# Layer 1's first half between the halves of layer 2 in every step of an edge pipeline

### What is the reference?

```python
def mish(x):
    return x * jnp.tanh(jax.nn.softplus(x))
src, dst = (edge_index[0], edge_index[1])
edge_feat = jnp.concatenate([x[src], x[dst], edge_attr], axis=-1)
h = mish(edge_feat @ W1 + b1)
messages = mish(h @ W2 + b2)
agg = jax.ops.segment_sum(messages, dst, num_segments=x.shape[0])
```

### What was edited?

TensorE's `step` issues `layer1(s + 2, parity, 0)` right behind the first half of layer 2 in every step that has a layer 1 at all, where it did so only in the first. In the other steps this call stood behind the second half of layer 2 and the sum. VectorE's, ScalarE's and GpSimd's programs are as they were.

```diff
             def step(s, parity, more=True, first=False, second=False):
                 layer2(s, parity, 0, first)
-                if first:
+                if more:
                     layer1(s + 2, parity, 0)
                 if not first and not second:
                     sum_half(s - 1, 1 - parity, 0)
...
                 if second:
                     sum_messages(s - 1, 1 - parity, first=True)
                 if more:
-                    if not first:
-                        layer1(s + 2, parity, 0)
                     layer1(s + 2, parity, 1)
```

### What did one profiled run look like?

The page is one execution under the profiler, slowest core; times in us unless marked ns, Lnnn a source line. Parts: engine busy times, 40 slices in busy tenths (PEclk is TensorE's granted clock), DMA queues, the critical chain, the costliest instruction groups (busy, mean ns, idle before and its releaser), DMA issues.

```text
span 537.6 us, 7479 instructions
## 1 busy us (share of the span) xinstructions
PE 507.3 (94%) x2738; PEld 422.3 (79%) x2738; DVE 431.5 (80%) x659; ACT 405.5 (75%) x466; POOL 182.0 (34%) x165
## 2 busy tenths in 40 slices
PE   4989987989999999999999999999899889999995
PEld 3656766878888888888888888888787678988983
DVE  7867547897988988988988998898887886776555
ACT  6789647798899898998998998989886615664640
POOL 2042377664265365465365356100000013101001
PEclk9999999999999999999999999999999999999998
DMA  8940165542252242242243242206006816997401
GB/s 227 310 94 1 40 184 173 161 148 77 80 158 63 93 156 64 92 156 78 81 152 86 81 144 84 74 1 247 8 0 195 282 61 173 306 307 232 117 1 39
DMA packets 38911, 67.62 MB, mean 126 GB/s; under 512 B 11508, under 2 KB 19992, under 8 KB 38888
## 3 DMA queue, kind: packets, MB, share of 16 engines
q0 software_dynamic: 10912, 35.73, 22.6%
q1 hardware_dynamic: 27976, 31.58, 18.8%
HBM read 65.65 MB, written 1.64 MB: 125 GB/s over the span
## 4 chain that ended last, share of the span: by engine, by line
PE 79%; DVE 10%; ACT 8%; issue 1%; DMA 0%; POOL 0%; DVEq 0%; SPq 0%
PE pc L1012 28%; PE pg L1024 9%; PE pg L1198 8%; PE pb L993 5%; PE pa L993 4%; PE pb L1184 3%; PE pa L1184 3%; PE pb L979 2%; PE pa L979 2%; PE pc L1184 2%; PE pa L877 2%; ACT oh_d L530 1%; DVE t L1414 1%; PE pa L953 1%; PE pb L1076 1%
## 5 line engine op out<-in xcount | busy, mean ns | idle before, releaser
L461 POOL DMA_INDIRECT edge_rows<-xs_rows,idx_rows x60 | 85.7, 1428 | 112.4 <-PE pa L993 89.3
L1012 PE MATMUL pc<-w_hi,h_hi 128*128 128x512 f32 x232 | 91.8, 396 | 3.0 <-DVE h_lo L1434 1.5
L1012 PE MATMUL pc<-w_hi,h_lo 128*128 128x512 f32 x232 | 90.4, 390 | 0.0
L1012 PE MATMUL pc<-w_lo,h_hi 128*128 128x512 f32 x232 | 90.3, 389 | 0.0
L629 ACT ACTIVATE t<-t 128x1024 f32<-128x1024 f32 x62 | 65.6, 1058 | 14.3 <-DVE t L1408 13.4
L461 POOL DMA_INDIRECT edge_rows<-xd_rows,idx_rows x60 | 64.4, 1073 | 19.5 <-issue 17.7
L631 ACT ACTIVATE t<-t 128x1024 f32<-128x1024 f32 x62 | 65.8, 1061 | 2.0
L1012 PEld LDWEIGHTS pc<-w_hi,h_hi 128*128 128x128 f32 x232 | 43.6, 188 | 12.1 <-issue 3.6
L1012 PEld LDWEIGHTS pc<-w_hi,h_lo 128*128 128x128 f32 x232 | 43.6, 188 | 9.2
L1012 PEld LDWEIGHTS pc<-w_lo,h_hi 128*128 128x128 f32 x232 | 43.6, 188 | 8.6
L1414 DVE SCALAR_TENSOR_TENSOR t<-t,pre 128x1024 f32<-128x1024 f32 x30 | 36.6, 1220 | 14.7 <-ACT t L631 14.7
(11 more groups left out here) (346 smaller groups left out, 1241.7 us busy)
## 6 DMA issues: line engine op xcount, KB each, us to landing
fw_raw<-in_L_ffn_W_dram SPq DMA_DIRECT2D x16, 1024.0 KB, 11.0
w_sb<-in_L_gnn_W_dram SPq DMA_DIRECT2D x2, 2048.0 KB, 9.9
gate_of<-gate_rows POOLq DMA_DIRECT2D x16, 256.0 KB, 6.8
ea_raw<-in_edge_attr_dram SPq DMA_DIRECT2D x8, 128.0 KB, 4.4
w_sb<-in_L_gnn_weight_dram SPq DMA_DIRECT2D x1, 1024.0 KB, 7.3
w_raw<-in_L_gnn_W_dram SPq DMA_DIRECT2D x1, 1024.0 KB, 8.4
w_sb<-in_L_gnn_W_dram SPq DMA_DIRECT2D x1, 1024.0 KB, 10.6
edge_rows<-xs_rows,idx_rows POOLq DMA_INDIRECT x60, 3.9
```

Source lines behind the costliest of these rows:

```text
L461: pool.indirect_dma_start(edge_rows[:, s % 2, which, t, :], None, (xs_rows, xd_rows)[which][:, :], bass.IndirectOffsetOnAxis(idx_rows[:, w ...
L1012: last = pe.matmul(dest[:, j, :], a[:, parity, k, at], b[:, k, :], start=n == 0, stop=n == 3 * DC - 1)
```

### What were the times without the change?

| | before |
|---|---|
| median of 3 runs | 542.12 us (539.66 to 544.48) |
| profiled execution, its own time | 539.39 us |
| span of its trace | 537.6 us |
| TensorE matmuls busy | 507.3 us (94%) |
| VectorE busy | 431.5 us (80%) |
| ScalarE busy | 405.5 us (75%) |
| GpSimd busy | 182.0 us (34%) |
| TensorE's share of the chain that ended last | 79% |

### What was predicted before the run?

The prediction took TensorE to bound the kernel, busy 20.00 of 20 us per step. To 542 us it added 77 us of pauses, giving 619, and 10 us for the clock: 629 us, range 612 to 652.

### Did it help?

The kernel now needs 18.0% more time.

| | before | after |
|---|---|---|
| median time | 540.89 us (539.48 to 544.48, 4 runs) | 639.03 us (635.6 to 640.88, 4 runs) |
| ratio | | 1.180 (95% interval 1.175 to 1.185) |
| span of the trace | 537.6 us | 633.8 us |
| TensorE matmuls busy | 507.3 us (94%) | 531.8 us (84%) |
| VectorE busy | 431.5 us (80%) | 431.2 us (68%) |

The kernel is 18% slower. The work of VectorE and ScalarE has not changed by more than 0.3 us. The time went into TensorE's waits and into matmuls that last longer.

What follows compares the result with a forecast made beforehand.

Steps and rivals of the forecast that it cites:

- What bounds the kernel: Where the change acts, TensorE is busy 20.00 of 20 us per step; nothing can be gained unless matmuls vanish.
- The main cause: Layer 1's first half waits for bank pb until VectorE's finish1 ends: 5.9 us in each of 13 steps, 77 us.
- The step that was mis-sized: the clock: Layer 1's half at half speed after every pause would add 35 us; under a third of it taken, 10 us.
- The prediction's rival: finish1 done before layer 2's first half ends, so TensorE never waits: 542 us; chance of within 1% 0.02.

### Why was the prediction right, and which term was too small?

The forecast was 629 us with a range of 612 to 652; the measured time is 639.03 us, from 540.89, inside the range and 10 us above the point.

**What bounds the kernel.** The prediction said that TensorE has no slack in a step, so that every pause of it shows in the time. That held: TensorE was busy for 20.00 of 20 us before, and the span grew by as much as 13 longer steps (7.4 us each, 96 us; measured 96.2).

**The main cause.** The moved half of layer 1 writes bank pb, which is free only when VectorE has done `finish1` on the values in it, the product that reads them for the last time. VectorE reaches that only behind the bias, cap, square and low part, and the bias waits for the very half of layer 2 that TensorE has just ended. So TensorE's own result starts the chain that it then waits for. The prediction said 5.9 us in each of 13 steps, 77 us. The trace after has 74.1 us in 13 waits of TensorE for `finish1`, 5.7 us each; with the end of the matmul ahead, the half begins 5.84 us later than it would without the pause, 76 us in all. That this release is the cause, and not the new order of the work, was shown by a kernel in the new order whose `finish1` reads another tile for this half, so that pb is free early. It leaves out the product with the bank's values, at the same 1.22 us for the operation, and it took 538.35 us, the kernel before beside it 542.4.

**The step that was mis-sized: the clock.** The prediction took "under a third" of 35 us, 10 us, for matmuls at half speed after the pauses, since the trace before only showed the granted clock at 0.50 some time after the last matmul of all. It fell in each of the 13 pauses instead. The half of layer 1 behind a pause took 4.06 to 4.26 us in place of 2.59 (the prediction had 2.7), 20 us over the 13 steps of the trace. With the pauses filled by matmuls of zeros in 12 of the steps the clock stayed at 1.00 there, the waiting chain was as long as ever, and the kernel took 620.07 us in place of 639.03: the clock was worth about 19 us. The term was half as large as it should have been, and that is nearly all of the 10 us by which the forecast was short. The Trainium skill, in "TensorE: Matmul & The Clock Gate", section "HAM oscillation — how this bites in real kernels", tells of a loop with a wait in each iteration, whose matmuls start at half clock every time. The trace agrees: the granted clock was 0.50 behind each pause, with 4.1 us for the half.

**The other side.** The prediction's rival was that `finish1` might be done before layer 2's first half ends, if ScalarE's results came early, leaving 542 us. It did not happen, and ScalarE's results did not come early enough for it: with `finish1` moved to the front of VectorE's order TensorE still waited 3.4 us a step, of which the last operations were ScalarE's exp and `finish1` itself, and the kernel took 618.35 us. So VectorE's fixed order explains 2.3 us of each pause of 5.7; the other 3.4 are ScalarE's exp, which ends 2 us after layer 2's half, and the 1.2 us of `finish1` itself. Whether the exp could come earlier was not tried. The prediction had put all of it to VectorE's order, which is enough for the size, but would mislead whoever tried to mend it there.

### What carries over to other kernels?

When a call moves forward in the order of an engine that is full, look up the last reader of the buffer that it writes, and follow the reader's engine back: if something ahead of it there waits for what the full engine has just made, the whole stretch between becomes a pause in every iteration. An order that works in the first step, for which VectorE has an order of its own, says nothing of the later ones. Price a repeated TensorE pause of the lengths seen here (3.4 to 5.7 us in nearly every step) as pause plus slow matmuls; 5.7 us of waiting cost 7.4.

### What did the runs show of the hardware?

A shorter pause gave back less than its length. With the half of layer 1 issued behind the sum's first half the pauses were 1.8 us shorter, yet TensorE's busy time rose from 531.8 to 539.7 us, and with `finish1` at the front of VectorE's order, 2.3 us shorter, to 539.4.

The granted clock in windows of 0.1 us shows two kinds of pause. In ten of the 13 steps of the changed kernel the clock fell 5.2 to 5.4 us into the pause and stood at 0.50 for 3.4 us, nearly all of it behind the pause. In the other three it fell about 2 us into the pause and stood at 0.50 for 6.8 us, of which 3.5 to 3.9 us passed while TensorE stood. The half of layer 1 took 4.06 to 4.26 us either way. With `finish1` at the front the early fall came in six steps, 2.0 to 2.3 us into the pause. TensorE stood for only 0.6 to 1.5 us more, so the whole half ran at 0.50 and took 5.14 us, almost twice its 2.59; in six others the clock fell around the end of the pause, and the half took 4.15 to 4.31 us. In the changed kernel TensorE was busy without a break for 17.5 us ahead of an early fall and ahead of late ones alike. What decides between the two kinds was not isolated.

With `finish1` at the front the 13 pauses were 5.14 us, 2.85 us, and eleven of 3.34 to 3.50 us. The clock held behind a single one, that of 3.34 us, while it fell 2.2 us into the shorter one of 2.85 us, whose half took 5.14 us. These windows show the pause of 3.34 us and what follows it:

```profile
396.00:399.00 3.00, 0.08 (x1) 0.08 (x1) 1.36 (x2) 1.58 (x2) 2.39 (x3) 1.00 0.74 199
399.00:402.00 3.00, 3.00 (x22) 2.69 (x23) 2.97 (x4) 0.00 (x0) 2.03 (x3) 1.00 0.68 223
```

The clock is 1.00 in both, and the half took 2.69 us. The Trainium skill warns in "TensorE: Matmul & The Clock Gate", section "Why this matters for your kernels", of pauses between bursts of matmuls. The runs agree for pauses of 2.85 to 6.14 us at this place, with the step above as the one exception seen. Since the clock held through 3.34 us and fell in 2.85 us, the length alone does not decide it.
